# Two query tiles of each head turned by VectorE and DRAM instead of one

**Profiler page.** How to read it: one execution, slowest core, us unless ns; L and a number is a source line. 1 busy time by engine, 2 the same in 40 slices (tenths; PEclk the granted TensorE clock), 3 DMA queues, 4 the chain that set the end, 5 groups by cost and what they waited for, 6 DMA issues and landing times. The chain is left out here.

```text
span 517.2 us, 10365 instructions
## 1 busy us (share of the span) xinstructions
PE 506.4 (98%) x3142; PEld 455.1 (88%) x3142; DVE 414.9 (80%) x1044; ACT 320.1 (62%) x656; POOL 340.6 (66%) x372
## 2 busy tenths in 40 slices
PE   7998999999999999999999999999999998999997
PEld 6786989989899889988998989988998897998897
DVE  6698797889788988989798978898898978764451
ACT  4786665767575756576675756585657656664430
POOL 3446776688767965787578876796678567962300
PEclk9998999999999999999999999999999999999999
DMA  7942030203011110203020302021011101010001
GB/s 267 133 87 67 0 94 1 73 21 91 0 54 37 46 46 4 69 19 91 0 71 20 91 0 67 24 48 43 28 43 27 46 14 38 3 52 1 0 22 61
DMA packets 19846, 24.56 MB, mean 47 GB/s; under 512 B 2288, under 2 KB 13552, under 8 KB 19696
## 3 DMA queue, kind: packets, MB, share of 16 engines
q1 hardware_dynamic: 18784, 23.24, 14.7%
q0 software_dynamic: 1040, 1.05, 2.4%
HBM read 17.99 MB, written 6.29 MB: 47 GB/s over the span
## 5 line engine op out<-in xcount | busy, mean ns | idle before, releaser
L1111 POOL TENSOR_TENSOR w_ffn<-w_ffn,term 128x1088 f32<-128x1088 f32 x60 | 152.7, 2545 | 73.7 <-DVE term L934 73.7
L719 ACT ACTIVATE work<-work,neg_max 128x128 f32<-128x128 f32 (+7 forms) x128 | 98.8, 772 | 34.6 <-DVE neg_max L919 34.6
L919 DVE CUSTOM_DVE_ANT_0 work<-ps_s,alibi 128x128 f32<-128x128 f32 (+7 forms) x128 | 96.0, 751 | 5.4 <-issue 4.9
L947 DVE TENSOR_TENSOR p_t_lo<-ps_t,p_t_hi 128x512 fp32r<-128x512 f32 (+3 forms) x160 | 85.5, 559 | 15.6 <-ACT p_t_hi L726 15.5
L1089 POOL TENSOR_SCALAR work<-work,inv_sum 128x128 f32<-128x128 f32 (+7 forms) x128 | 95.8, 748 | 0.0
L726 ACT ACTIVATE p_t_hi<-ps_t 128x512 fp32r<-128x512 f32 (+3 forms) x160 | 74.1, 496 | 26.2 <-PE ps_t L570 26.1
L570 PE MATMUL ps_t<-ident,work 128*128 128x128 f32 x496 | 73.6, 275 | 1.7 <-DVE p_t_lo L947 1.6
L448 PE MATMUL ps_u<-p_t_hi,v_hi 128*128 128x512 f32 x192 | 66.5, 346 | 2.3 <-DVE p_t_lo L962 1.9
L702 ACT ACTIVATE qk_hi<-ps_u,bias_now 128x512 fp32r<-128x512 f32 x64 | 44.2, 691 | 37.9 <-PE ps_u L450 37.8
L448 PE MATMUL ps_s<-qk_hi 128*128 128x128 f32 (+2 forms) x192 | 67.2, 350 | 0.5 <-DVE qk_lo L895 0.5
L450 PE MATMUL ps_u<-p_t_hi,v_lo 128*128 128x512 f32 x192 | 66.9, 349 | 0.0
(11 more groups left out here) (123 smaller groups left out, 1187.3 us busy)
## 6 DMA issues: line engine op xcount, KB each, us to landing
scratch<-blocks SPq DMA_DIRECT2D x64, 80.0 KB, 2.3
raw<-scratch SPq DMA_DIRECT2D x16, 320.0 KB, 2.9
qk_raw<-w_qk SPq DMA_DIRECT2D x16, 256.0 KB, 2.8
w_ffn<-idx SPq DMA_DIRECT2D x1, 2176.0 KB, 10.7
v_raw<-w_v SPq DMA_DIRECT2D x8, 256.0 KB, 2.7
o_raw<-w_o SPq DMA_DIRECT2D x8, 256.0 KB, 3.0
acc<-b_out POOLq DMA_DIRECT2D x1, 1024.0 KB, 18.1
out<-acc SPq DMA_DIRECT2D x8, 128.0 KB, 1.7
```

The costliest lines, as they stand in the source:

```text
L719: act.activation(slot(i), slot(i), ACT.Exp, bias=neg_max[:, col:col + 1], scale=-1.0, accum_out=row_sum[:, col:col + 1]).then_inc(exp_done, 1)
L919: dve.tensor_tensor_reduce(slot(i).rearrange("p (b c) -> p b c", b=banks), made_of, alibi[:, p, S - width:S].rearrange("p (b c) -> p b c", ...
L947: dve.tensor_tensor(p_rows(1, i, g), ps_t[:, room, 0:len(turned(i, g)) * P].rearrange("p (j q) -> p j q", q=P), p_rows(0, i, g).bitcast(F3 ...
L1111: pool.tensor_tensor(piece, piece, term[:, :], ALU.add).then_inc(term_added, 1)
```

**Timings so far.**

| what | value |
|---|---|
| time, median of 3 runs | 517.4 us (517.08 to 519.28) |
| profiled execution, its time and its span | 519.0 us, 517.2 us |
| TensorE busy | 506.4 us (98%) |
| VectorE busy | 414.9 us (80%) |
| ScalarE busy | 320.1 us (62%) |
| GpSimd busy | 340.6 us (66%) |
| hardware DMA queue | 14.7% of 16 engines' span |

**Reference program.**

```python
xn = layernorm(x)                                   # 1024 x 256
q, k, v = split(xn @ qkv_w + qkv_b)                 # 16 heads of 128
scores = einsum('bhid,bhjd->bhij', q, k) + alibi    # causal, -slope * (i - j)
attn = softmax(scores, axis=-1)
ctx = einsum('bhij,bhjd->bhid', attn, v)
h = silu(xn @ lut[gate_idx].T) * (xn @ lut[up_idx].T)
out = x + (ctx @ out_w + out_b) + h @ lut[down_idx].T
```

**Modification.** Tile 5 goes the way of tile 4: `PLACED` is now two tiles, each with its own semaphores and its own scratch in DRAM. The data come back into the tile's own slot of `work` and not into `raw`, which is gone; tiles 0 and 1 get an area of their own (`work_low`), so that the slots of tiles 4 and 5 stay free. `term` has two buffers, so that VectorE may be one look-up ahead of GpSimd. On the DMA queue the blocks leave ahead of the refill of the weights. The steps of the units, of the look-ups and of the splitting of weights are new; in the tail `("turn", 5)` is gone and `("placed", 5)` comes after `("turn", 7)`.

```diff
-QK_W_AT = 6
+QK_W_AT = 4
+QK_W_FIRST_AT = 7
-O_W_AT = 5
+O_W_AT = 3
-SUM_AT = 1, 2, 4, 7
+SUM_AT = 1, 2, 6, 7
-BLOCKS_AT = 6
-PLACED_HI_AT = 2
-PLACED_LO_AT = 2
+BLOCKS_AT = 6, 6
+PLACED_HI_AT = 2, 2
+PLACED_LO_AT = 2, 2
-PLACED = 4
+PLACED = 4, 5
-GROUPS = [-(-(i + 1) // 4) if i != PLACED else 0 for i in range(NT)]
+GROUPS = [-(-(i + 1) // 4) if i not in PLACED else 0 for i in range(NT)]
...
     STEADY: [
-        (("q1", 0), ("k1", 0), ("_out0", 1), ("_out1", 2), ("nq0", 3), ("_pv1-", 4), ("_pv1", 4),
-         ("nk0", 5), ("v0", 5), ("v1", 6), ("v2", 6), ("pv0", 7)),
-        (("k1", 0), ("q1", 0), ("_out2", 1), ("v3", 2), ("_out3", 2), ("_pv1-", 4), ("_pv1", 4),
-         ("nq0", 5), ("nk0", 6), ("pv0", 7)),
+        (("k1", 0), ("_out0", 0), ("q1", 1), ("_out1", 1), ("nk0", 2), ("_pv1-", 4), ("_pv1", 4),
+         ("v0", 5), ("v1", 6), ("v2", 6), ("nq0", 7), ("pv0", 7)),
+        (("q1", 0), ("v3", 1), ("k1", 1), ("_out2", 2), ("_out3", 3), ("_pv1-", 4), ("_pv1", 4),
+         ("nq0", 6), ("nk0", 6), ("pv0", 7)),
...
-TERM_AT = 1, 2, 4, 7
-TERM_LATE_AT = 0, 3, 4, 7
+TERM_AT = 0, 2, 3, 7
+TERM_LATE_AT = 0, 2, 3, 7
...
-        raw = sb("raw", [P, BANDS * BAND])
+        work_low = sb("work_low", [P, 3 * P])
-        term = sb("term", [P, LUT_PIECE])
+        term = sb("term", [P, 2, LUT_PIECE])
...
             def move(n, p):
-                sp.wait_ge(blocks_turned, head_no(n, p) + 1)
...
+                for t, i in enumerate(PLACED):
+                    sp.wait_ge(blocks_turned, n * (2 * len(PLACED)) + p * len(PLACED) + t + 1)
+                    for a in range(BANDS):
+                        sp.dma_start(scratch[t][:, :, a, :].rearrange("b p x -> p b x"),
+                                     blocks_of(i)[a * B32:(a + 1) * B32, :, :, :].rearrange("p b j c -> p b (j c)")
+                                     ).then_inc(blocks_out[t], 16)
+                for t, i in enumerate(PLACED):
+                    sp.wait_ge(blocks_out[t], n * (32 * BANDS) + (p + 1) * (16 * BANDS))
+                    sp.dma_start(slot(i),
+                                 scratch[t][:, :, :, :].rearrange("b p a x -> (b p) (a x)")).then_inc(blocks_back[t], 16)
...
             def refill(n, to_the_end):
+                move(n, 0)
                 sp.wait_ge(qk_w_hi, n * 2 + 3)
                 sp.wait_ge(qk_w_lo, n * 2 + 3)
                 sp.dma_start(qk_raw[:, :, :], w_qk[n * 2 + 3]).then_inc(qk_landed, 16)
-                move(n, 0)
...
             def turn(n, p, i, back):
-                if i == PLACED:
+                if i in PLACED:
                     return
...
-            def turn_blocks(n, p):
-                dve.wait_ge(normed, tile_no(n, p, PLACED) + 1)
+            def turn_blocks(n, p, t):
+                i = PLACED[t]
+                dve.wait_ge(normed, tile_no(n, p, i) + 1)
                 if not (isinstance(n, int) and n == 0 and p == 0):
-                    dve.wait_ge(blocks_out, n * (32 * BANDS) + p * (16 * BANDS))
+                    dve.wait_ge(blocks_out[t], n * (32 * BANDS) + p * (16 * BANDS))
+                dve.transpose(blocks_of(i).rearrange("p b j c -> p j b c"),
+                              slot(i).rearrange("p (j b c) -> p j b c", b=BANDS, c=B32)).then_inc(blocks_turned, 1)
...
-            def place_lo(n, p):
+            def place_lo(n, p, t):
+                i = PLACED[t]
+                dve.wait_ge(placed_hi, head_no(n, p) * len(PLACED) + t + 1)
+                dve.tensor_tensor(placed_rows(1, i), placed_raw(i), placed_rows(0, i).bitcast(F32),
                                   ALU.subtract).then_inc(placed_lo, 1)
```

More of the change, by code:

```diff
@@ L42 @@
 WARM_UP = 36, 14
-QK_W_AT = 6
+QK_W_AT = 4
+QK_W_FIRST_AT = 7
 V_W_AT = 2
-O_W_AT = 5
+O_W_AT = 3
 ALIBI_AT = 3
-SUM_AT = 1, 2, 4, 7
+SUM_AT = 1, 2, 6, 7
 FFN_LO_AT = {3: 0, 4: 1, 6: 2, 7: 3}
 LAG = 3
-BLOCKS_AT = 6
-PLACED_HI_AT = 2
-PLACED_LO_AT = 2
+BLOCKS_AT = 6, 6
+PLACED_HI_AT = 2, 2
+PLACED_LO_AT = 2, 2
 B32 = 32
 BANDS = P // B32
-PLACED = 4
-BAND = (PLACED + 1) * B32
-GROUPS = [-(-(i + 1) // 4) if i != PLACED else 0 for i in range(NT)]
+PLACED = 4, 5
+BLOCK_COLS = sum(i + 1 for i in PLACED) * P
+GROUPS = [-(-(i + 1) // 4) if i not in PLACED else 0 for i in range(NT)]
 GROUPS_BEFORE = [sum(GROUPS[:i]) for i in range(NT + 1)]
@@ L106 @@
     FIRST: [
-        (("q1", -1), ("k1", 1), ("nq0", 2), ("v0", 3), ("v1", 4), ("nk0", 5), ("pv0", 7), ("v2", 7)),
-        (("v3", 0), ("q1", 1), ("k1", 2), ("_pv1-", 3), ("_pv1", 4), ("nk0", 5), ("nq0", 6),
+        (("q1", -1), ("k1", 3), ("v0", 3), ("nk0", 5), ("nq0", 5), ("v1", 6), ("v2", 6), ("pv0", 7)),
+        (("q1", 0), ("k1", 1), ("v3", 2), ("nk0", 3), ("_pv1-", 4), ("_pv1", 4), ("nq0", 6),
          ("pv0", 7)),
@@ L123 @@
 }
-TAIL = (("turn", 5), ("placed", PLACED), ("gate_up", 0), ("out", 0), ("out", 1), ("turn", 6), ("gate_up", 1), ("turn", 7),
-        ("gate_up", 2), ("pv", 1), ("gate_up", 3), ("out", 2), ("gate_up", 4), ("gate_up", 5),
+TAIL = (("placed", 4), ("gate_up", 0), ("out", 0), ("out", 1), ("turn", 6), ("gate_up", 1), ("turn", 7),
+        ("placed", 5), ("gate_up", 2), ("pv", 1), ("gate_up", 3), ("out", 2), ("gate_up", 4), ("gate_up", 5),
         ("out", 3), ("gate_up", 6), ("gate_up", 7), ("gate_up", 8), ("gate_up", 9), ("gate_up", 10),
         ("gate_up", 11))
-TERM_FIRST_AT = 2, 3, 6, 7
-TERM_SECOND_AT = 1, 2, 4, 7
-TERM_AT = 1, 2, 4, 7
-TERM_LATE_AT = 0, 3, 4, 7
+TERM_FIRST_AT = 2, 4, 6, 7
+TERM_SECOND_AT = 1, 2, 3, 7
+TERM_AT = 0, 2, 3, 7
+TERM_LATE_AT = 0, 2, 3, 7
 def term_at(kind, p, i):
@@ L195, in block_ffn @@
         work = sb("work", [P, sum(SLOT_W)])
-        raw = sb("raw", [P, BANDS * BAND])
-        blocks = sb("blocks", [P, BANDS, PLACED + 1, B32])
+        work_low = sb("work_low", [P, 3 * P])
+        blocks = sb("blocks", [P, BLOCK_COLS])
         xn_t = [sb(f"xn_t_{s}", [P, KT, S], F32R) for s in ("hi", "lo")]
@@ L249, in block_ffn @@
         unit_used, term_ready = sem("unit_used"), sem("term_ready")
-        blocks_turned, blocks_out = sem("blocks_turned"), sem("blocks_out")
-        blocks_back = sem("blocks_back")
+        blocks_turned = sem("blocks_turned")
+        blocks_out, blocks_back = [[sem(f"blocks_{i}_{where}") for i in PLACED] for where in ("out", "back")]
         placed_hi, placed_lo = sem("placed_hi"), sem("placed_lo")
@@ L258, in block_ffn @@
         qk_w_lo, v_w_lo, o_w_lo, ffn_w_lo = sem("qk_w_lo"), sem("v_w_lo"), sem("o_w_lo"), sem("ffn_w_lo")
-        scratch = nc.dram_tensor("scratch", (BANDS, B32, BANDS, BAND), F32).ap()
+        scratch = [nc.dram_tensor(f"scratch_{i}", (BANDS, B32, BANDS, (i + 1) * B32), F32).ap() for i in PLACED]
         block = ctx.enter_context(nc.Block())
@@ L267, in slot @@
         def slot(i, width=None):
+            if i < 2:
+                return work_low[:, i * P:i * P + (i + 1) * P]
             at = SLOT_AT[i % 4]
@@ L285, in p_rows, with part_of, placed_raw, placed_rows @@
             return rows[:, :, PT_BACK - P:]
[L287 to L294, removed]
+        def part_of(i):
+            at = 0 if i == PLACED[0] else (PLACED[0] + 1) * P
+            return slice(at, at + (i + 1) * P)
+        def placed_raw(i):
+            return slot(i).rearrange("p (a j c) -> p j a c", a=BANDS, c=B32)
+        def placed_rows(part, i):
+            rows, q = p_t[part][:, 0:(i + 1) * PT_ROW].rearrange("p (j q) -> p j q", q=PT_ROW), (i - 4) * P
+            return rows[:, :, q:q + P].rearrange("p j (a c) -> p j a c", c=B32)
+        def blocks_of(i):
+            return blocks[:, part_of(i)].rearrange("p (b j c) -> p b j c", b=BANDS, c=B32)
         def head_no(n, p):
@@ L369, in silu_tile @@
         def silu_tile(u):
-            return term[:, (u % 2) * HALF:(u % 2 + 1) * HALF]
+            return term[:, u % 2, 0:HALF]
         def h_raw(u):
@@ L423, in refill @@
                     sp.dma_start(v_raw[:, :, :], w_v[n + 2]).then_inc(v_landed, 16)
+                move(n, 1)
+                if not to_the_end:
                     sp.wait_ge(qk_w_hi, n * 2 + 4)
@@ L426, in refill @@
                     sp.dma_start(qk_raw[:, :, :], w_qk[n * 2 + 4]).then_inc(qk_landed, 16)
-                move(n, 1)
                 sp.wait_ge(o_w_hi, n + 1)
@@ L517, in unit @@
                     if c == 1:
-                        pe.wait_ge(placed_lo, head_no(n, p))
+                        pe.wait_ge(placed_lo, head_no(n, p) * len(PLACED))
                     if p == 0 and c == 0:
@@ L640, in _ @@
                     pe.wait_ge(p_lo, HEADS * HEAD_GROUPS)
-                    pe.wait_ge(placed_lo, HEADS)
+                    pe.wait_ge(placed_lo, HEADS * len(PLACED))
                     units += 1
@@ L736, in make_alibi, with place_hi @@
                                scale=2.0 ** -0.5 if second else 0.5).then_inc(alibi_ready, 1)
-            def place_hi(n, p):
-                act.wait_ge(blocks_back, n * 32 + p * 16 + 16)
-                act.activation(placed_rows(0), placed_raw(), ACT.Copy).then_inc(placed_hi, 1)
```

(53 more changed lines are left out.)

**Estimate beforehand.** The prediction took TensorE to bound the kernel: 517.4 us, minus 9.6 us of transposes leaving it, plus 2.5 us coming back as its waits, gives about 510 us, with a range of 505 to 519 us.

**After the run.** Faster: a run takes 1.3% less time than it did.

The kernel took 511.75 us (median of 4 runs, 511.61 to 512.44) against 517.38 us before: a ratio of 0.987, with a 95% interval of 0.985 to 0.989. That is 5.6 us less, where 9.6 us of transposes left TensorE. The profiled execution took 511.61 us, with a span of 509.8 us. The profiled execution before was 1.6 us above its median, because TensorE's granted clock halved for a few microseconds in its second head, so spans of the two traces are compared by pairs of heads that lie clear of that.

The account below looks back on a forecast made before the run.

Parts of the forecast that it names:

- TensorE bounds the kernel, and what leaves it is the gain: Tile 5's six transposes per head leave always-busy TensorE: 0.60 us per head, 9.6 us over 16 heads, all on the path.
- Some of the gain comes back as TensorE's waits: VectorE, with little slack, frees the score and unit banks, so 2 to 3 us return as waits of TensorE.
- the data come back from DRAM in time: Second trip through DRAM starts at the same step as the first and has until the third step of the next head.
- The new orders take nothing from TensorE: The second term buffer and new unit order loosen GpSimd and VectorE and cost TensorE nothing.
- VectorE gets 29 us more: Per head VectorE loses two evictions of tile 5 and gains a transpose and a placement: net +1.84 us, some 29 us in all.
- the placement's price: VectorE's placement of 768 columns, taken as 1613 ns for 640 columns times 1.2: 1.94 us per head.
- the share of VectorE: VectorE's work per head after the change: 25.6 of 27.0 us, 95%, still below TensorE.
- The rival, VectorE as the pace of each head and 522 us: VectorE's 25.6 us plus about 2 us of waits make a head 27.9 us; chance of slower by over 0.5%: 0.18.

**Why the time came out as forecast, and which steps behind it did not.**

The forecast was 510 us, 505 to 519; the kernel took 511.75 us, 5.6 us less than before.

**TensorE bounds the kernel, and what leaves it is the gain: right, and the main cause.** With the new orders and both term buffers kept but the sixth tile turned on TensorE again, the kernel took 519.4 us; the tile's way over VectorE and DRAM is therefore worth 7.65 us in these orders, out of 16 x 0.60 = 9.6 us of transposes. Everything else in the change, without it, made the kernel 1.9 us slower than before. What the tile would gain in the old orders of the later pairs was not run.

**Some of the gain comes back as TensorE's waits: right that it does, wrong on how; that the size is near is luck.** The forecast took off 2.5 us, a guess that no row gave, and put it down to score and unit banks that VectorE, with little slack, would free late. 9.6 - 5.6 = 4.0 us were missing, and the trace shows one wait in the first head of each pair that is not for a bank: the context product of the second half (probabilities times v) waits for the low placement of the sixth tile. The two placements follow each other on VectorE from 238.87 to 240.55 us, and TensorE is there at about 240.06: its two transposes start at 239.92, and with the wait taken away the product followed them after 0.14 us. Counted from the first scores of the pair, VectorE was done with the placement after 11.8 us before the change and after 12.35 us with it, while TensorE came to the product after 12.5 us before and now comes after 11.9: what was slack is a wait. With the placement's signal given ahead of it and VectorE's work left as it was, a pair of heads fell from 54.82 to 54.43 us, and the time to 508.83 and 509.39 us in the two executions at full clock. That the data come back from DRAM in time was right; that VectorE has still to write two low parts between then and the product was not counted.

**The new orders take nothing from TensorE: wrong for one tile placed.** They fit two placed tiles: with one, TensorE waits in each pair ahead of the seventh tile's turn for the room in PSUM that the sixth tile's transposes still hold, and a pair takes 55.93 us against 55.71 before. In the first pair the new order does help with two tiles: with the old order there, TensorE stopped for 2.8 us, the clock fell to half, and the first pair took 48.78 us instead of 45.92, in the one execution that was made.

**VectorE gets 29 us more: mis-sized, 21.3 us measured (414.9 to 436.2).** The step that failed is the placement's price, 1.94 us for 768 columns, scaled from the mean of 1613 ns that the old placement of 640 columns showed. That mean held a wait for GpSimd: in the profile before, 14 of the 16 began during one of its additions of a look-up, and all 14 ended 0.67 to 0.70 us after it; the one that ran while GpSimd had nothing running took 0.81 us. One of them in VectorE's timeline before, then the addition in GpSimd's:

```profile
241.35 1.73 DVE L962 TENSOR_TENSOR p_t_lo<-raw,p_t_hi 128x640 fp32r<-128x640 f32 x1
```

```profile
239.85 2.55 POOL L1111 TENSOR_TENSOR w_ffn<-w_ffn,term 128x1088 f32<-128x1088 f32 x1 [2.07 <-DVE term L934]
```

In the new order the placements of all but the first and last pairs stand where GpSimd rests; over all heads they average 0.98 (640 columns) and 0.95 us (768): 5.0 us more in all instead of 31. In their place more of the look-ups now begin while GpSimd is at work, five of the eight in a pair where it was three, and they went from 1020 to 1346 ns, 19.6 us more. The two errors cancel in large part, which is luck, so the share of VectorE, forecast at 95%, came out at 93% between 150 and 210 us.

**The rival, VectorE as the pace of each head and 522 us: did not come.** With VectorE's work kept, at 55.49 of 60 us, and the one wait taken away, TensorE was busy for all 60. Load alone did not slow it; a late result on VectorE did.

Where the missing 4.0 us stand: the six pairs between the first and the last fell by 4.94 us (334.31 to 329.37), where twelve turns are 7.2, so 2.26 us are missing there; taking the one wait away gave 2.20 us of it back. The last pair and the tail fell by 1.65 us, where three turns are 1.8. The rest, some 1.6 us, must lie in the first pair; this is an estimate by subtraction, since the trace of before has its half clock there, and no run took it apart. The 1.9 us for the orders and the 7.65 us for the tile give the result together (5.75 against 5.6 us), and the placement's wait lies inside the tile's share.

**What to carry to other kernels.**

When an engine that is always busy loses work, look for the result that it will next come to early: here TensorE came 0.6 us sooner to a product whose operand VectorE wrote 0.6 us later. A mean duration from a row is a price only at that place in the schedule; before scaling it, see in the timeline whether another engine held it up. An operation of VectorE that meets GpSimd is to be moved together with GpSimd's work: one step earlier cost 40 us here, some 27 of them in pauses of TensorE and most of the rest in the clock that fell after them.

**What the runs showed of the hardware.**

A subtraction on VectorE with both inputs in SBUF took 0.81 us at the least for 640 columns. It took 1.73 us (median) before the change, where most began 1.50 us into an addition of GpSimd, and 2.42 us (mean) with the placement one step earlier, where most began 0.39 us into one; both ended about 0.68 us after the addition. With the sixth tile back on TensorE, the 13 that began while GpSimd had nothing running took 0.81 or 0.82 us. The look-up behaves in the same way: 0.83 us at the least, and up to 2.50 us after the change. VectorE's timeline of the kernel after, then GpSimd's:

```profile
242.76 2.50 DVE L953 TENSOR_SCALAR term<-codes,entry,table 128x1088 f32<-128x1088 uint8 x1
```

```profile
242.13 2.55 POOL L1134 TENSOR_TENSOR w_ffn<-w_ffn,term 128x1088 f32<-128x1088 f32 x1 [3.64 <-DVE term L953]
```

The look-up begins 0.63 us into the addition, and ends 0.58 us after it. The Trainium skill, page "SBUF — State Buffer", section "Who interferes with whom", says that VectorE and GpSimd share a pair of SBUF ports as an exclusive lock, that a VectorE instruction with two SBUF inputs contends for it with a GpSimd instruction that reads SBUF, as a `tensor_scalar` in a two-port mode does, and that the later one is blocked while the first holds it. By that rule the later operation should end about its own duration after GpSimd's; the two ends, 0.68 and 0.58 us behind, against 0.81 and 0.83 us alone, agree with it roughly. That the look-up runs in such a mode is argued from its waits and not shown by a run.

Evictions from PSUM, which have one input there, did not change: 681 ns for 512 columns before and 675 ns after.

TensorE's clock: with the first pair in the old order TensorE had nothing to do from about 46 to 48.7 us, and the granted clock then stood at 0.50, 1.2 instead of 2.4 GHz, until about 54 us. With the first placement a step earlier it stood idle from about 252.6 to 255 us, and the clock was 0.50 from 256 to 258 us. In the profile of the kernel after the mean granted clock is 1.000.
